# One transformer block on one core: choice of experts moved later, one normalisation moved to ScalarE, scores and products spread evenly over the steps

## The edit

Five things are changed together. (1) In each step of the main part one `score` is issued (before: none, one or two), and the product is cut into three pieces of 192, 160 and 160 columns, in three of four steps (before: two halves in two of four). The copy of the finished unit moves one step later with it. (2) The second layernorm of the first half is one ScalarE activation for each of four token tiles, and GpSimd copies the result to the second place; before, VectorE wrote both, eight instructions. GpSimd works out the shift. (3) The mix of unit 4 is shared between VectorE and GpSimd, as in units 0 to 3. (4) The logits are copied out of PSUM early; the choice of experts, the weights, the ranks and the slots come behind the last maximum (n = 212 to 222), and with them the scatter. (5) PSUM bank 7 takes scores in more steps, and the first transposition of gathered rows comes at n = 248 in place of 242. Order of loads on GpSimd changes accordingly.

```diff
--- before.py
+++ after.py
@@ -337,17 +337,17 @@
 
         TAIL = ALL - LEAD + 4
         LAST = STEPS * (UNITS - 1)
-        FIRST_X = ALL - 14
+        FIRST_X = ALL - 8
 
 
 
 
         TURN, RETURN = 9, 15
-        RETURNS = {NQ: 29, NQ + 1: STEPS, NQ + 2: RETURN}
+        RETURNS = {NQ: 29, NQ + 1: 24}
 
         def has_seven(n):
             u, r = n // STEPS, n % STEPS
-            return n >= PEEL and (r >= RETURNS.get(u, RETURN) or r < TURN - 2 and u != NQ + 2)
+            return n >= PEEL and (r >= RETURNS.get(u, RETURN) or r < TURN - 2)
 
         RING, at_step = [], {4: -1, 5: -2, 7: -3}
         for n in range(TAIL):
@@ -378,17 +378,16 @@
             19: (0, "wo", 0), 22: (0, "wo", 1),
             STEPS + 12: (0, "xn2T", 2), STEPS + 13: (0, "copy", 2), STEPS + 14: (0, "xn2T", 3),
             STEPS + 15: (0, "copy", 3), STEPS + 17: (0, "logits", 0),
-            STEPS + 27: (0, "rank", 0),
-            3 * STEPS - 3: (1, "combT", 0), 3 * STEPS + 2: (1, "wo", 0), 3 * STEPS + 6: (1, "wo", 1)}.items()}
+            3 * STEPS - 4: (0, "rank", 0), 3 * STEPS - 2: (1, "combT", 0), 3 * STEPS + 2: (1, "wo", 0), 3 * STEPS + 6: (1, "wo", 1)}.items()}
 
 
         SIDE = {NQ * STEPS + n: w for n, w in {
             21: ("add", 0), 23: ("stats", 0), 25: ("add", 1), 27: ("stats", 1), 29: ("stats", 2), 31: ("stats", 3),
-            33: ("spread", 0), 35: ("norm", 0), 37: ("norm", 1), 39: ("norm", 2), 41: ("norm", 3),
-            43: ("norm", 4), 45: ("norm", 5), 47: ("norm", 6), 49: ("norm", 7),
-            STEPS + 19: ("best", 0), STEPS + 21: ("index", 0), STEPS + 23: ("chosen", 0),
-            STEPS + 25: ("weights", 0), STEPS + 29: ("slots", 0), STEPS + 31: ("slots", 1),
-            STEPS + 33: ("base", 0)}.items()}
+            33: ("spread", 0), STEPS + 19: ("logits", 0),
+            3 * STEPS - 12: ("best", 0), 3 * STEPS - 11: ("index", 0), 3 * STEPS - 10: ("chosen", 0),
+            3 * STEPS - 9: ("weights", 0), 3 * STEPS - 4: ("slots", 0), 3 * STEPS - 3: ("slots", 1),
+            3 * STEPS - 2: ("base", 0)}.items()}
+        NORMS = {NQ * STEPS + 37 + k: k for k in range(4)}
 
         def shares(qd):
             return omg.rearrange("p (q j) -> p q j", q=NQ)[:, qd].unsqueeze(1).to_broadcast([P, 4, 4])
@@ -757,11 +756,12 @@
 
             def mix(u):
 
+                qd, hf = u % NQ, u // NQ
                 pool.wait_ge(oT_read, 4 * u + 1)
-                nc.gpsimd.tensor_tensor(den_g, den_r, shares(u), ALU.mult).then_inc(oT_read, 1)
+                nc.gpsimd.tensor_tensor(den_g, den_r, shares(qd), ALU.mult).then_inc(oT_read, 1)
                 pool.wait_ge(lin_scaled, 2)
                 pool.wait_ge(oT_read, 4 * u + 3)
-                nc.gpsimd.tensor_tensor(mixed(u), mixed(u), linear(u, 0), ALU.add).then_inc(oT_read, 1)
+                nc.gpsimd.tensor_tensor(mixed(qd), mixed(qd), linear(qd, hf), ALU.add).then_inc(oT_read, 1)
 
             FILLS = [(0,), (1, 2), (3, 4), (5, 6, 7)]
             pool.wait_ge(xg_set, 1)
@@ -789,16 +789,24 @@
                 pool.wait_ge(top_ready, hf + 1)
                 nc.gpsimd.tensor_tensor(pw_e, e_base, pw_d, ALU.pow).then_inc(pexp_ready, 1)
 
-            reciprocal_root(slice(0, 4), 5)
-            for u in (UNITS - 2, UNITS - 1):
+            def stage(u):
                 pool.wait_ge(av_ps, 8 * (u - 1))
                 stage_v(u, u % 2, u % NQ)
-                if u == UNITS - 2:
-                    second_exp(0)
-                    load_gate_up(NQ + 1)
+
+            reciprocal_root(slice(0, 4), 5)
+            pool.wait_ge(rstd_ready, 5)
+            nc.gpsimd.tensor_tensor(shift[:, 0:4], less[:, 0:4], rstd[:, 0:4], ALU.mult).then_inc(shift_ready, 1)
+            stage(UNITS - 2)
+            mix(NQ)
+            pool.wait_ge(xn2_ready, 4)
+            nc.gpsimd.tensor_copy(xn2[:, :, 1, 0:H], xn2[:, :, 0, 0:H]).then_inc(xn2_ready, 4)
+            load_gate_up(NQ + 1)
+            stage(UNITS - 1)
+            second_exp(0)
+            load_gate_up(NQ + 2)
             pool.wait_ge(xg_filled, 16 * (E + 1))
+            pool.wait_ge(xn2_ready, 8)
             scatter(0)
-            load_gate_up(NQ + 2)
 
             def load_down(chunks):
                 for c in chunks:
@@ -996,6 +1004,14 @@
                     act.wait_ge(xn2T_ps, 2 * hf + n - 1)
                     nc.scalar.copy(xn2T[:, n - 2], psum[:, bank(hf, n + 2)]).then_inc(xn2T_ready, 1)
 
+            def second_norm(n):
+
+                if n == 0:
+                    act.wait_ge(shift_ready, 4)
+                    act.wait_ge(xg_filled, 16 * (E + 1))
+                nc.scalar.activation(xn2[:, n, 0, 0:H], x[:, n], ACT.Identity, bias=shift[:, n:n + 1],
+                                     scale=rstd[:, n:n + 1]).then_inc(xn2_ready, 1)
+
             def osb_copy(u, par):
                 act.wait_ge(av_ps, 8 * u + 8)
                 act.wait_ge(lin_scaled, 2)
@@ -1024,8 +1040,10 @@
                     act.wait_ge(res_ready[2], 1)
                     mid_part(3, slice(0, HB), resid_3).then_inc(mid_ready[2], 1)
 
-                if r == 2 and t > 3 and not (isinstance(n, int) and n >= TAIL):
+                if r == 3 and t > 3 and not (isinstance(n, int) and n >= TAIL):
                     osb_copy(u - 1, (t // STEPS - 1) % 2)
+                if isinstance(n, int) and n in NORMS:
+                    second_norm(NORMS[n])
                 if isinstance(n, int) and n in POST:
                     hf, f, k = POST[n]
                     if f == "copy":
@@ -1280,21 +1298,21 @@
                 if last:
                     link(ins)
 
-            def second_norm(hf, k, n):
+            def second_norm(k, n):
                 if k == n == 0:
-                    dve.wait_ge(rstd_ready, 5 + hf)
-                    if hf:
-                        dve.wait_ge(scattered[0], 16 * K * 4)
-                    else:
-                        dve.wait_ge(xg_filled, 16 * (E + 1))
-                m = 4 * hf + n
+                    dve.wait_ge(rstd_ready, 6)
+                    dve.wait_ge(scattered[0], 16 * K * 4)
+                m = 4 + n
                 V.tensor_scalar(xn2[:, n, k, 0:H], x[:, m], mv[:, m, 0:1], rstd[:, m:m + 1],
                                 ALU.subtract, ALU.mult).then_inc(xn2_ready, 1)
 
-            def best(hf):
+            def take_logits(hf):
 
                 dve.wait_ge(lg_ps, hf + 1)
                 V.tensor_copy(lg, psum[:, bank(hf, 6), 0:4 * E].rearrange("p (n e) -> p n e", e=E)).then_inc(lg_read, 1)
+
+            def best(hf):
+
                 dve.wait_ge(lg_read, hf + 1)
                 for n in range(4):
                     ins = V.max(top[:, n], lg[:, n])
@@ -1317,6 +1335,8 @@
             def row_weights(hf):
 
                 dve.wait_ge(pexp_ready, hf + 1)
+                if not hf:
+                    dve.wait_ge(xg_filled, 16 * (E + 1))
                 link(V.tensor_scalar(pw_s, pw_e, 1.0, None, ALU.add))
                 link(V.reciprocal(xn2[:, :, 0, H], pw_s))
                 V.tensor_tensor(xn2[:, :, 1, H], xn2[:, :, 0, H], pw_e, ALU.mult)
@@ -1353,14 +1373,14 @@
                     dve.wait_ge(lin_ready, len(LIN))
                     V.reciprocal(lin_r, lin_raw[:, :, P:]).then_inc(lin_inv, 1)
                 if r in (TURN + 1, TURN + 3) and t > STEPS:
-                    if isinstance(u, int) and u > NQ:
+                    if isinstance(u, int) and u > NQ + 1:
                         if r == TURN + 1:
                             mix(u - 1, (u + 3) % NQ, 1)
                     elif r == TURN + 1:
                         mix_sums(u - 1)
                     else:
                         mix_outputs(u - 1, (u + 3) % NQ)
-                if isinstance(n, int) and n == TAIL + 6:
+                if isinstance(n, int) and n == TAIL + 8:
                     dve.wait_ge(combT_ps, 3)
                     V.tensor_copy(combT[:, 0], psum[:, bank(1, 0)]).then_inc(combT_ready, 1)
                 if isinstance(n, int) and n == LAST + 3:
@@ -1376,9 +1396,9 @@
                     if f == "stats":
                         second_stats(0, k, last=k == 3)
                     if f == "spread":
-                        spreads(0, 4)
-                    if f == "norm":
-                        second_norm(0, k // 4, k % 4)
+                        spreads(0, 4, first=True)
+                    if f == "logits":
+                        take_logits(0)
                     if f == "best":
                         best(0)
                     if f == "index":
@@ -1467,10 +1487,11 @@
             xgT_copy(2)
             hidden_half(1, 0)
             for n in range(4):
-                second_norm(1, 0, n)
+                second_norm(0, n)
             hidden_half(1, 1)
             for n in range(4):
-                second_norm(1, 1, n)
+                second_norm(1, n)
+            take_logits(1)
             best(1)
             best_index()
             choose(1)
@@ -1664,10 +1685,12 @@
```

(25 more changed lines are left out.)

## The program it belongs to

```python
x = hidden_states                                   # 1 x 1024 x 256, float32
# attention on layernorm(x): 16 heads of 16, rotary q and k
attn = softmax(q @ k.T / 4) @ v
mem_out = (elu(q)+1) @ (sum_s (elu(k)+1) v) / ((elu(q)+1) . sum_s (elu(k)+1))
g = sigmoid(gate)
x = x + (g * mem_out + (1 - g) * attn) @ Wo.T
# mixture of 8 experts, best 2 for each token, F = 688
xf = layernorm(x)
top_v, top_i = top_k(xf @ router_w.T, 2)
combine = sum_k one_hot(top_i) * softmax(top_v)
y[e] = (silu(xf @ gate_w[e].T) * (xf @ up_w[e].T)) @ down_w[e].T
x = x + sum_e combine[:, e] * y[e]
```

## Where the time went without the edit

| what | value |
|---|---|
| time, median of 3 runs | 400.92 us (399.83 to 401.22) |
| the profiled execution | 400.98 us, span 398.8 us, granted clock 0.989 |
| TensorE matmul busy | 378.0 us, 95% |
| TensorE weight loads busy | 247.5 us, 62% |
| VectorE busy | 244.6 us, 61% |
| ScalarE busy | 212.1 us, 53% |
| GpSimd busy | 138.2 us, 35% |
| chain that ended last | PE 72%, DVE 20%, issue 4%, ACT 2%, POOL 1% |

### Its profile

How to read it: one execution, slowest core, us unless ns; L and a number is a source line. 1 busy time by engine, 2 the same in 40 slices (tenths; PEclk the granted TensorE clock), 3 DMA queues, 4 the chain that set the end, 5 groups by cost and what they waited for, 6 DMA issues and landing times.

```text
span 398.8 us, 10371 instructions
## 1 busy us (share of the span) xinstructions
PE 378.0 (95%) x4317; PEld 247.5 (62%) x4318; DVE 244.6 (61%) x498; ACT 212.1 (53%) x375; POOL 138.2 (35%) x137
## 2 busy tenths in 40 slices
PE   7999888999999999998989999999999999999992
PEld 3465563444444454444534443899989997997991
DVE  7887969988989888679799620477233232230310
ACT  4569637887878888557668979421221212212120
POOL 8239883330411406003026241115733131413322
PEclk9999989999999999999999999999999999999997
DMA  7226015556392947914005198521544122232242
GB/s 265 96 101 95 25 32 80 92 140 206 89 307 40 301 120 228 291 41 143 2 2 202 53 346 310 161 81 51 182 92 60 28 40 41 41 43 29 36 120 28
DMA packets 22957, 46.26 MB, mean 116 GB/s; under 512 B 4464, under 2 KB 15344, under 8 KB 22064
## 3 DMA queue, kind: packets, MB, share of 16 engines
q0 software_dynamic: 9536, 31.47, 29.2%
q1 hardware_dynamic: 12988, 13.87, 13.5%
q10 hardware_dynamic: 388, 0.27, 0.2%
HBM read 23.63 MB, written 16.65 MB: 101 GB/s over the span
## 4 chain that ended last, share of the span: by engine, by line
PE 72%; DVE 20%; issue 4%; ACT 2%; POOL 1%; DVEq 0%; POOLq 0%; ACTq 0%
PE psum L1534 68%; DVE mem L1209 12%; DVE mem L1154 1%; PE psum L1853 1%; PE psum L1698 1%; ACT mem L1013 1%; DVE mem L1120 1%; DVE mem L1257 1%; PE psum L1724 1%; PE psum L1742 1%; DVE mem L1164 1%; ACT mem L1019 0%; POOL mem L642 0%; DVE mem L1291 0%; DVE mem L1124 0%
## 5 line engine op out<-in xcount | busy, mean ns | idle before, releaser
L1534 PE MATMUL psum<-mem 128*32 128x256 f32 (+9 forms) x4185 | 364.9, 363 | 11.1 <-DVE mem L1209 5.8
L1534 PEld LDWEIGHTS psum<-mem 128*32 128x32 f32 (+6 forms) x4185 | 234.3, 124 | 133.2 <-DVE mem L1209 31.5
L1209 DVE TENSOR_REDUCE mem<-psum 128x1 f32<-128x1024 f32 x128 | 152.1, 1218 | 28.5 <-PE psum L1534 28.1
L1019 ACT ACTIVATE mem<-psum 128x512 f32<-128x512 f32 x216 | 122.9, 598 | 41.6 <-PE psum L1534 39.3
L1044 ACT ACTIVATE mem<-psum 128x384 f32<-128x384 f32 (+3 forms) x32 | 14.6, 456 | 67.8 <-PE psum L1534 67.8
L808 POOL DMA_INDIRECT sum_d<-mem x17 | 26.7, 1570 | 64.0 <-ACT mem L1052 38.6
L756 POOL DMA_DIRECT2D mem<-gate_up x21 | 15.5, 745 | 75.4 <-DMA mem<-mem 75.4
L1402 DVE COPY mem<-mem 128x3 f32<-128x3 f32 x18 | 3.2, 176 | 52.2 <-PE psum L1853 52.2
L1415 DVE TENSOR_TENSOR mem<-mem,psum 128x384 f32<-128x384 f32 (+3 forms) x32 | 16.1, 506 | 28.5 <-ACT mem L1047 26.6
L1052 ACT ACTIVATE mem<-psum,mem 128x256 f32<-128x256 f32 x18 | 8.5, 474 | 41.1 <-PE psum L1534 38.7
L1013 ACT ACTIVATE mem<-psum 128x1024 f32<-128x1024 f32 x20 | 19.6, 1024 | 3.5 <-PE psum L1534 3.4
(11 more groups left out here) (139 smaller groups left out, 203.3 us busy)
## 6 DMA issues: line engine op xcount, KB each, us to landing
xg_d<-mem POOLq DMA_DIRECT2D x8, 1165.5 KB, 13.9
mem<-gate_up POOLq DMA_DIRECT2D x8, 688.0 KB
mem<-gate_up POOLq DMA_DIRECT2D x8, 624.0 KB
mem<-down POOLq DMA_DIRECT2D x4, 1024.0 KB, 9.9
mem<-mem SPq DMA_DIRECT2D x54, 64.0 KB, 3.2
mem<-mem SPq DMA_DIRECT2D x18, 128.0 KB, 4.4
mem<-xg_d SPq DMA_DIRECT2D x16, 129.5 KB, 2.3
mem<-x SPq DMA_DIRECT2D x4, 256.0 KB, 3.7
```

Source lines behind the costliest of these rows:

```text
L1019: nc.scalar.activation(prob[:, t % 8], psum[:, score_bank(n, t)], ACT.Exp, scale=HD ** -0.5).then_inc(exp_ready, 1)
L1209: V.tensor_reduce(mx[:, par, k:k + 1], banks(2 * (k % 2), 2), AX.X, ALU.max).then_inc(max_ready, 1)
L1534: return nc.tensor.matmul(*a, **k)
```

## Measured

The edit cost 2.0% of the run time.

The changed kernel takes 408.5 us (407.48 to 408.64, 4 runs) against 400.72 us before (399.83 to 401.22, 4 runs): a ratio of 1.0195, with a 95% interval of 1.0177 to 1.0213. It is slower by 1.8 to 2.1%, where 8 us less were forecast. The profiled execution took 408.64 us, with a span of 406.7 us at a granted clock of 0.973 (before 0.989).

What follows compares the result with a forecast made beforehand. The prediction took TensorE and VectorE to bound the kernel where the change acts. It summed 6.5 (units 4 and 5) + 3 (plain units) - 1.5 (costs) = 8 us, giving 393.0 us, range 388.0 to 399.0.

Steps and rivals of the forecast that it cites:

- 1.5 us for all costs together: Deduction for extra weight loads, four delayed exponentials, unit 4's mix through GpSimd, and choice and scatter in the tail: 1.5 us.
- the strongest way to the other side: Attention's plain steps 3% slower, some 6 us; scatter 5 us late for the first expert; time about 403 us.
- 6.5 us for relieving VectorE in units 4 and 5: Units 4 and 5: some 9 us of side work leaves VectorE ahead of the last maximum; 6.5 us expected back.
- 0.7 us for each plain unit: Four plain units: one score every step gives each 1.22 us reduction an even two-step slot; 0.7 us each, 3 us.
- Thirds as a cost: Product in thirds: half as many weight loads again, counted within the 1.5 us of costs.

## Looking back

### Why the prediction was wrong

The prediction gave 393.0 us (388 to 399) and 0.87 for faster; the kernel took 408.5 us against 400.7.

**The main cause: the first gathered rows came late, and TensorE stood still for them.** With the choice of experts behind the last maximum, the scatter into the expert lists began at 229.6 us in place of 212.5. The load of the first gathered rows was issued at 241.7 us, behind four down loads (three of 1024 KB, one of 896 KB) that GpSimd had issued from 239.75 us on, and took 8.63 us. TensorE waited 8.0 us for it. With one wait added, so that the down loads come behind those rows, the same load took 2.06 us, TensorE waited 1.1 us, and the kernel took 400.8 us, the time of the kernel before within its interval. With the choice and the scatter put back in their old place the stall was gone too, at 401.9 us.

**The step that failed: 1.5 us for all costs together.** The prediction did say that the choice and the scatter now sit in the tail and that the first rows may come late, and it named 5 us for that as the strongest way to the other side. Into the sum it took 1.5 us for this and all other costs. What it left out was the chain from the last slot to the landed row. In the trace of before the eight scatters took 10.0 us from the first start to the end of the last, and a transfer to or from the lists landed a median 2.7 us behind its issue. In the changed kernel the slots were ready at 226.7 us. Added up from there, with 10.1 us for the scatters, 2.8 us for the last to land and 2.1 us for an undisturbed load of the rows, that gives about 242 us at the earliest (an estimate); a gate-up load ahead of the scatter let it start at 229.6 us only. TensorE came to the rows at 242.5 us. That left no room, and the down loads, issued behind the first rows before, were now ahead of them. What that costs stood in the trace of before too: with the down loads outstanding, the third row load took 7.7 us to land, but TensorE came to it late enough to wait at most 0.2 us. Whether the scatter ahead of that gate-up load would have been enough was not tried. Moved work was priced by what it takes on its engine and not by what its result must still pass through.

**A second cost, not counted at all: the clock.** After the 8.0 us of standstill TensorE's granted clock was 0.50 (1.2 GHz) from 250.45 to 255 us and 0.82 on average in the microsecond after that, and the way from the arrived rows to the last turn took 10.0 us, against 8.3 us with the stall removed and the clock at 1.00 (2.4 GHz). That is 1.8 us on top of the wait. The page "TensorE: Matmul & The Clock Gate" of the Trainium skill, section "What's actually happening", says that the clock of an idle TensorE falls to half and comes back only when it has been busy for a while. By that rule, the trace agrees: 0.50 behind the standstill of 8.0 us, 1.00 again from 257 us on, and 1.00 throughout where the wait was 1.1 us.

**6.5 us for relieving VectorE in units 4 and 5: mis-sized, it was 1.5.** The prediction expected to get 6.5 us back in units 4 and 5 from some 9 us less work of VectorE. In its own rows TensorE was idle for only some 4.5 us of these stretches (55.1 us busy of 59.6), so 6.5 us could not come out of its waits alone. VectorE's busy time fell by 0.8 us in the stage of unit 4 and by 5.7 us in that of unit 5; the stages together fell from 59.55 to 58.05 us. The stage of unit 4 took 30.9 us before and after. With the down loads held and the normalisation put back on VectorE it took 30.8 us and the kernel 401.2 us, against 400.8 us with the down loads held alone: moving the norms bought nothing that these runs resolve. The new place of the choice was worth 2.9 us in the stage of unit 5 (30.1 us with it put back). The mix on GpSimd took at least 1.7 us of that back: with the down loads held and the mix on VectorE again TensorE waited 0.17 us in place of 1.91, and the kernel took 397.8 us in place of 400.8. In one execution with the mix on GpSimd the clock fell behind that wait as well, which cost 1.5 us more. The prediction had read the chain of waits, which alternates between VectorE's maxima and its side work, as if every piece of side work were worth its length.

**0.7 us for each plain unit: right in direction, a little high, and not for the reason given.** Three plain units took 67.4 us before and 65.9 us after, so 0.5 us each. The prediction put this down to one score in every step; with that alone, three plain units took 67.4 us. The step pattern alone, on the kernel before, took 399.2 us against 400.2.

**Thirds as a cost: wrong.** The prediction counted half as many weight loads again against the change. With even scores and the product still in halves the kernel took 402.1 us; with the product in thirds over three steps, and the copy of the finished unit one step later, 399.2 us and 65.9 us for three plain units. This new cut of the product earns the gain that was credited to the even scores; which part of it does so stays open: the waits of weight loads for VectorE, 3.4 us in a unit before, are 2.3 us with even scores and halves, and are not listed with thirds.

### What to carry to other kernels

When work is moved later, follow its result to its first reader through every issue, landing and queue, and compare that with the moment at which the reader comes; slack in the old trace need not be slack in the new one. Look at which bulk loads were behind a small urgent load and are now ahead of it: one wait ahead of the bulk loads was worth 7.7 us here. Work taken off an engine counts only where that engine ended the wait, and here handing a piece of a short chain to GpSimd cost more than it freed: 1.7 us of waiting for 0.95 us of VectorE's work.

### What the runs showed of the hardware

A load of 129.5 KB that SyncE issued took 8.63 us with four loads of 896 to 1024 KB of GpSimd's queue outstanding, and 2.06 us without them, although the two were issued by different engines. The packets of the two queues (q0 is GpSimd's, q1 SyncE's), kernel after, first from 241.7 to 245.5 us, then from 245.5 to 250.3 us:

```profile
q0 software_dynamic: 152, 1.15, 78.0%
```

```profile
q0 software_dynamic: 242, 1.78, 88.3%
q1 hardware_dynamic: 211, 0.20, 12.1%
```

With the down loads held, from 242 to 244.1 us, in which the first two row loads came almost whole:

```profile
q1 hardware_dynamic: 274, 0.26, 46.9%
```

For 3.8 us behind the issue of the first row load no packet of the rows moved at all; then the queues moved about as many packets each (242 and 211), but those of the down loads carried 1.78 MB and those of the rows 0.20 MB. The page "DMA: Bandwidth & Descriptors" of the Trainium skill, section "Queues, rings and completion order", says that each DMA engine takes turns between the queues that have work, a packet at a time. The trace agrees for the second stretch: taking turns by packet leaves the queue with the small packets few bytes. For the 3.8 us ahead of it no run here shows a reason.

TensorE's clock fell for a stretch in places without a long standstill, too. With the mix put back on VectorE the granted clock was 0.67 on average from 241 to 246 us, behind a wait of 1.85 us, while behind the wait of 1.1 us it stayed at 1.00. And behind the same wait of 1.91 us, in two kernels that are the same up to there, it was 1.00 from 190 to 194 us in one trace and 0.67 in the other. So stages of single traces that differ by 1 to 2 us are compared here only where their granted clocks agree.
